# Block-diagonal keys for one score matmul a step, and separate semaphores in a routed mixture

## The chip, the cores and the metric

The kernel runs on one core of a Trainium2 chip. The metric is device time in microseconds (us) of the whole program, lower is better; times of a kernel are medians over several runs. The core has TensorE (PE in the profile), which multiplies matrices into PSUM, VectorE (DVE), ScalarE (ACT), GpSimd (POOL) and SyncE (SP). All five run their own instruction streams and wait for each other by semaphores. In this kernel SP issues all plain DMAs and POOL the indirect ones.

## The reference

Four layers follow each other on 16 sequences of 512 tokens and 256 features, in float32, each with a residual: an attention with a compressive memory, a mixture of experts, then the two that matter here. The third is a windowed attention with 16 heads of 16 features, beside a linear recurrence and a perceptron, cut to its core:

```
h = layernorm(x); q, k, v = heads(h @ WQ + bQ), heads(h @ WK + bK), heads(h @ WV + bV)
scores = einsum('bhqd,bhkd->bhqk', q, k) / sqrt(16)
allowed = (diff >= 0) & (diff < 128)          # diff = query position - key position
attn = softmax(where(allowed, scores, -inf))
ao = einsum('bhqk,bhkd->bhqd', attn, v)
x1 = x + g * (ao @ WO + bO) + (1 - g) * ssm_out
out = x1 + gelu(layernorm(x1) @ W1 + b1) @ W2 + b2
```

The fourth is a mixture of 8 experts in which each of the 8192 tokens goes to one expert, the one with the largest logit:

```
logits = x @ gate_w.T; sel = argmax(logits); rw = sigmoid(max(logits))
for e in range(8):
    xs = x * (rw * (sel == e))[:, None]
    out = out + (xs @ w_up[e].T) * silu(xs @ w_gate[e].T) @ w_down[e].T
```

## The kernel before

`network` calls four phases in turn, each with its own weights, tiles and semaphores; an engine barrier stands between them. Matrix products in float32 are done as three fp32r matmuls of high and low halves (`three`, lines 72 to 74).

**Attention, `attn1_phase`.** It goes through the 16 sequences one at a time (`body(it)` on each engine). For a sequence it computes queries and keys by feature (`queries_keys`), values and gates, then spreads them: `spread_qk(j)` multiplies by a 0/1 matrix so that slot j of `q4` and `k4` holds two heads, one in partitions 0 to 63 and one in 64 to 127. A head has 16 features, kept four times, for the products of high and low halves: 64 rows. ACT copies the query slots out of PSUM (`q4_copy`), DVE the key slots (`k4_copy`, line 1813). Slots 0 to 2 are made during the perceptron of the sequence before, slots 3 to 7 in the first steps; from slot 3 on all use one bank for queries and one for keys, so the matmuls of slot j+1 wait for the copies of slot j.

The attention itself has 32 steps (`NS`) of two heads and one block of 128 queries; the first eight score 128 keys, the others 256. A step's work is spread over engines: TensorE writes the mask into a bank of `s_ps` with a bf16 matmul (line 2041) and adds the scores, one matmul a head on 64 rows (line 2045). DVE takes the negated maximum (`maxima`, 1833), ACT two exponentials with their sums (1658), DVE the reciprocals (1838), POOL multiplies (`normalise`, 1575), TensorE transposes the probabilities (2057, three steps later), ACT copies them (1669), TensorE multiplies by the values (2077, two steps later still). `s_ps` has two banks and `prob` four buffers. The order within a step on TensorE is: scores(n), spread of slot n+4 if there is one, transposes(n-3), values(n-5).

Other work is placed by hand between the steps: on POOL `add_bias` at steps 4, 7, 10, 13 (the first waits for `gate_scale`, at step 6 on DVE), `inverse_deviations` of the next sequence at 16, `mix` at 18 and 26 and `mix_end` at 20 and 28; on DVE `state_lo` at 11, `norm` at 12, `hn_of` at 20; on TensorE `mix` (output projection, 14 matmuls) after steps 17, 25 and 33. Then follow the next sequence's projections and the perceptron, whose operands are the tiles `h2T_hl` and `ff_hl`.

**Routed mixture, `top1_phase`.** For each sequence the router's chain normalises, transposes, takes logits, chooses an expert and finds a place in that expert's region of `sorted_rows` in device memory; POOL writes the rows there with indirect DMAs (2380). Each engine starts with a wait for all seven loads, two of which are the experts' weights of 2 and 1 MB. `plan` on DVE then works out which blocks of 128 rows belong to which expert. POOL fills the rest of each region's last block with blank rows, by eight indirect DMAs (2392) after the plan. SP waits for plan, scatters and blanks, and loads the 71 blocks (2357), which the expert's matmuls work through.

The lines of a step's scores are:

```
r4 = slice(j % 2 * 4 * DH1, (j % 2 + 1) * 4 * DH1)
for h in range(2):
    slot = 2 * (j // 2) + h
    last = nc.tensor.matmul(s_ps[:, n % 2, h, keys_of(i)], q4[r4, slot, i * P:(i + 1) * P], k4[r4, slot, keys_], ...)
```

Of the kernel before, what the change touches and what calls it, by code (L numbers as in the profile page):

```python
# [1305 lines left out]
def attn1_phase(nc, x, out, wqk_d, wvg_d, bw_d, cw_d, wo_d, w1_d, w2_d, spread_d, cols_d, rows_d, b1_d, a_d, window_d, half_d, ident_d):  # L1306
# [7 lines left out]
    with ExitStack() as ctx:  # L1314
# [9 lines left out]
        def halves(nm, shape):  # L1324
            return [sb(f"{nm}_{h}", shape, F32R) for h in ("hi", "lo")]
# [67 lines left out]
        k4 = sb("k4", [P, PAIRS1, SEQ], F32R)  # L1393
# [18 lines left out]
        h2T_hl = halves("h2T", [P, DC, SEQ])  # L1412
# [3 lines left out]
        ff_hl = halves("ff", [P, 2, SEQ])  # L1416
# [26 lines left out]
        q_in_psum = sem("q_in_psum")  # L1443
        qhi_ready = sem("qhi_ready")
# [56 lines left out]
        def head_of(j, h):  # L1501


            return 4 * (j // 2) + 2 * h + j % 2
# [253 lines left out]
        def _(dve):  # L1758
            order = Order(dve, dve_order)
            link = order.link  # L1760
            nc.vector.memset(v[:].rearrange("p t h e -> p (t h e)"), 0.0)
            dve.wait_ge(const_in, 16 * CONSTS)
# [47 lines left out]
            def k4_copy(it, j):  # L1810
                dve.wait_ge(k4_in_psum, it * PAIRS1 + j + 1)
                after(dve, s_ready, it * NS)
                nc.vector.tensor_copy(k4[:, j], k4_ps[j]).then_inc(k4_ready, 1)
# [149 lines left out]
        def _(pe):  # L1963
# [65 lines left out]
            def scores(it, n):  # L2029
                i, j = divmod(n, PAIRS1)  # L2030
                G = it * NS + n
                if n < PAIRS1:
                    pe.wait_ge(q4_ready, it * PAIRS1 + 2 * (n // 2) + 2)
                    pe.wait_ge(k4_ready, it * PAIRS1 + 2 * (n // 2) + 2)
# [7 lines left out]
                r4 = slice(j % 2 * 4 * DH1, (j % 2 + 1) * 4 * DH1)  # L2042
                for h in range(2):
                    slot = 2 * (j // 2) + h
                    last = nc.tensor.matmul(s_ps[:, n % 2, h, keys_of(i)], q4[r4, slot, i * P:(i + 1) * P], k4[r4, slot, keys_], start=False, stop=(h == 1), skip_group_check=True)  # L2045
# [154 lines left out]
def top1_phase(nc, src, dst, wgu_d, wd_d, gate_d, ident_d, half_d, tri_d, table_d):  # L2200
# [4 lines left out]
    CAP = N  # L2205
# [8 lines left out]
    with ExitStack() as ctx:  # L2214
# [17 lines left out]
        TABLE = 2 * NE1 + NSEQ * T + NB + NSEQ * T + 1  # L2232
        table = sb("table", [P, TABLE])
        cuts = list(itertools.accumulate([0, NE1, NE1, NSEQ * T, NB, NSEQ * T, 1]))
        falling, region_base, ids, block_no, fills, row_no = (table[:, a:b] for a, b in zip(cuts, cuts[1:]))
# [32 lines left out]
        rest = sb("rest", [P, NE1])  # L2268
# [60 lines left out]
        LOADS = 7  # L2329
# [4 lines left out]
        def _(sp):  # L2334
# [5 lines left out]
            for dst_, src_ in ((gate[:], gate_d), (ident[:], ident_d), (half[:], half_d), (tri[:], tri_d), (table[:], table_d), (wgu_raw[:], wgu_d), (wd_raw[:], wd_d)):  # L2340
                sp.dma_start(dst_, src_).then_inc(loaded, 16)
            for s in range(1, min(RING, NSEQ)):
                load(s)
            sp.wait_ge(ready, 1)
# [3 lines left out]

            sp.wait_ge(planned, 1)
# [12 lines left out]
        def _(pool):  # L2362
# [27 lines left out]
            pool.wait_ge(planned, 1)  # L2390
            for e in range(NE1):
                nc.gpsimd.indirect_dma_start(  # L2392
                    out=sorted_rows[:, :], out_offset=bass.IndirectOffsetOnAxis(ap=rest_i[:, e:e + 1], axis=0),
                    in_=blank[:, :], in_offset=None, bounds_check=(e + 1) * CAP - 1, oob_is_err=False).then_inc(rest_blanked, 16)
# [7 lines left out]
        def _(act):  # L2402
# [18 lines left out]
            for s in range(NSEQ + 1):  # L2421
# [6 lines left out]
                if s == 1:  # L2428
                    act.wait_ge(loaded, 16 * LOADS)
# [34 lines left out]
        def _(dve):  # L2464
# [52 lines left out]
            def plan():  # L2517

                link(nc.vector.tensor_tensor(count[:], fill[:, T], region_base, ALU.subtract))
                nc.vector.tensor_scalar(rest[:], fill[:, T], row_no, None, ALU.add)  # L2520
                link(nc.vector.tensor_tensor(over[:], count[:].unsqueeze(2).to_broadcast([P, NE1, NSEQ * T]), fills.unsqueeze(1).to_broadcast([P, NE1, NSEQ * T]), ALU.is_gt))
                nc.vector.tensor_copy(rest_i[:], rest[:])
# [202 lines left out]
def ffn1_layout(gate_w, w_gate, w_up, w_down):  # L2725
# [6 lines left out]
        one(np.arange(NE1, 0, -1)), one(np.arange(NE1) * (NSEQ * SEQ)), np.arange(tiles)[None, :] * P + np.arange(P)[:, None],  # L2732
        one(np.arange(tiles + NE1 - 1)), one(np.arange(tiles) * P), np.arange(P)[:, None]], 1).astype(f32)
# [63 lines left out]
```

## Time and profile before

| what | value |
|---|---|
| median of 3 runs | 4847.79 us (4845.15 to 4848.94) |
| the profiled execution | 4853.39 us, its span 4851.6 us |
| busy: PE, DVE, ACT, POOL | 4193, 2997, 2460, 2320 us |
| granted TensorE clock, mean | 0.95 of full speed |
| attention of layer 1, from its first loads | about 2657 to 4527 us, of it 2722 to 4525 at clock 1.00 |
| routed mixture | from 4530 us; router to 4711 at clock 0.50, blocks after it at 0.94 |

Busy time is the time in which an engine had an instruction in work; matmuls are pipelined, so their durations overlap, and the start of one to the start of the next says more than the duration. In a timeline a row merges neighbouring instructions of one line (x4), and the bracket says how long the engine was idle before and what ended it.

### The profile page before, as it was taken

What the parts mean: (1) busy time and instruction counts of PE and PEld (TensorE: products, weight loads), DVE (VectorE), ACT (ScalarE), POOL (GpSimd) and SP (SyncE); (2) the same over time, 40 slices, a digit from 0 to 9 for tenths busy, and PEclk for the clock granted to TensorE, in tenths of its full rate; (3) what the DMA queues carried; (4) which work ended last, traced back from release to release, by engine and by line L of the source; (5) the groups of instructions that cost most, each with busy time, mean ns of one, the idle gap of its engine ahead of it and who ended that gap; (6) DMA issues with size and microseconds to landing.
All of it is one profiled execution on the core that took longest, in us unless ns stands there. A gap on an engine that the chain in (4) does not pass through costs nothing. (4 is left out here: it accounts for less than half of the span.)

```text
span 4851.6 us, 148816 instructions
## 1 busy us (share of the span) xinstructions
PE 4193.3 (86%) x61140; PEld 3297.0 (68%) x61140; DVE 2996.8 (62%) x7226; ACT 2459.7 (51%) x5553; POOL 2319.7 (48%) x2391
## 2 busy tenths in 40 slices
PE   3888888889888886888887699999999999999568
PEld 2776777677667775777776467677666666666557
DVE  3777777777776765777776555555555555554446
ACT  3545555555454442323232566666666666666336
POOL 4666656666676630000000455555555555555365
PEclk8999999999999998999999899999999999999659
DMA  2212222222222111000001000000000000000234
GB/s 83 56 47 60 64 50 51 68 58 50 55 66 51 43 43 53 18 26 18 26 18 50 24 10 10 10 10 10 14 15 10 10 10 10 10 10 6 87 120 125
DMA packets 152048, 188.15 MB, mean 39 GB/s; under 512 B 28253, under 2 KB 112352, under 8 KB 149984
## 3 DMA queue, kind: packets, MB, share of 16 engines
q1 hardware_dynamic: 144528, 160.98, 12.3%
q0 software_dynamic: 6864, 17.99, 1.0%
q8 instruction: 465, 7.62, 0.7%
q14 instruction: 191, 1.56, 0.1%
HBM read 68.48 MB, written 44.19 MB: 23 GB/s over the span
## 5 line engine op out<-in xcount | busy, mean ns | idle before, releaser
L1575 POOL TENSOR_TENSOR c_prob<-c_prob,c_inv 128x512 f32<-128x512 f32 (+1 forms) x512 | 481.0, 948 | 595.2 <-DVE c_inv L1838 585.1
L1658 ACT ACTIVATE c_prob<-c_s_ps,c_nmax 128x256 f32<-128x256 f32 (+1 forms) x1024 | 455.5, 456 | 222.4 <-DVE c_nmax L1833 221.5
L1833 DVE TENSOR_REDUCE c_nmax<-c_s_ps 128x2 f32<-128x512 f32 (+1 forms) x512 | 317.1, 620 | 357.3 <-PE c_s_ps L2045 340.3
L848 POOL TENSOR_TENSOR a_swap<-a_swap,a_sin 128x512 f32<-128x512 f32 x128 | 204.1, 1595 | 540.4 <-DMA a_swap<-a_raw 540.4
L212 POOL TENSOR_TENSOR b_var<-b_mv,b_eps 128x4 f32<-128x4 f32 x16 | 8.5, 533 | 696.7 <-DVE b_mv L304 696.6
L889 ACT COPY a_raw<-a_w_ps 128x512 f32<-128x512 f32 x256 | 150.3, 587 | 329.8 <-PE a_w_ps L74 329.7
L2057 PE MATMUL c_t_ps<-c_ident,c_prob 128*128 128x128 f32 x1792 | 305.9, 287 | 13.3 <-POOL c_prob L1575 11.7
L1669 ACT COPY c_pT<-c_t_ps 128x512 f32<-128x512 f32 (+1 forms) x512 | 277.9, 543 | 48.2 <-PE c_ab_ps L2077 48.2
L1170 PE MATMUL a_w_ps<-a_mem,a_sT 64*32 64x65 f32 x14848 | 216.2, 226 | 94.5 <-issue 91.0
L252 ACT ACTIVATE b_s_sb<-b_gu_ps 128x512 f32<-128x512 f32 x144 | 86.1, 598 | 369.1 <-PE b_gu_ps L74 369.1
L1170 PEld LDWEIGHTS a_w_ps<-a_mem,a_sT 64*32 64x32 f32 x14848 | 170.5, 106 | 146.0 <-issue 125.8
L72 PE MATMUL b_y_ps<-b_wd_hi,b_h_hi 128*128 128x256 f32 x576 | 176.9, 307 | 94.2 <-DVE b_acc L406 47.3
L72 PE MATMUL a_w_ps<-a_xT_hi,a_wqk_hi 128*128 128x512 f32 x512 | 233.4, 456 | 18.7 <-DVE a_x_ln L968 11.3
L2045 PE MATMUL c_s_ps<-c_k,c_q 64*128 64x256 f32 (+1 forms) x1024 | 247.5, 322 | 0.0
L72 PE MATMUL b_gu_ps<-b_xT_hi,b_wgu_hi 128*128 128x512 f32 x576 | 234.3, 407 | 10.7 <-DVE b_xT_lo L373 10.7
L2057 PEld LDWEIGHTS c_t_ps<-c_ident,c_prob 128*128 128x128 f32 x1792 | 188.7, 140 | 80.0 <-POOL c_prob L1575 15.6
L1874 DVE TENSOR_TENSOR c_ff_lo<-c_ff,c_ff_hi 128x512 fp32r<-128x512 f32 x128 | 88.5, 692 | 248.3 <-ACT c_ff_hi L1699 248.3
L73 PE MATMUL b_gu_ps<-b_xT_hi,b_wgu_lo 128*128 128x512 f32 x576 | 232.7, 404 | 0.0
L74 PE MATMUL b_gu_ps<-b_xT_lo,b_wgu_hi 128*128 128x512 f32 x576 | 230.0, 399 | 0.0
L2045 PEld LDWEIGHTS c_s_ps<-c_k,c_q 64*128 64x128 f32 x1024 | 150.8, 184 | 106.9 <-issue 93.1
L73 PE MATMUL a_w_ps<-a_xT_hi,a_wqk_lo 128*128 128x512 f32 x512 | 217.4, 425 | 2.8 <-issue 2.8
L74 PE MATMUL a_w_ps<-a_xT_lo,a_wqk_hi 128*128 128x512 f32 x512 | 216.4, 423 | 3.0 <-issue 2.8
(403 smaller groups left out, 13744.0 us busy)
## 6 DMA issues: line engine op xcount, KB each, us to landing
a_swap<-a_raw SPq DMA_DIRECT2D x1024, 64.0 KB
d_xb<-sorted_rows SPq DMA_DIRECT2D x71, 130.0 KB
a_x_ln<-x SPq DMA_DIRECT2D x128, 64.0 KB, 2.1
a_acc<-x SPq DMA_DIRECT2D x64, 128.0 KB, 2.8
after_attn<-a_acc SPq DMA_DIRECT2D x64, 128.0 KB, 2.5
b_x_in<-after_attn SPq DMA_DIRECT2D x16, 512.0 KB, 4.5
after_ffn<-b_acc SPq DMA_DIRECT2D x16, 512.0 KB, 3.2
c_x_in<-after_ffn SPq DMA_DIRECT2D x16, 512.0 KB, 4.6
```

The costliest lines, as they stand in the source:

```text
L72: nc.tensor.matmul(out, w[0], x[0], start=start, stop=False, **options)
L73: nc.tensor.matmul(out, w[1], x[0], start=False, stop=False, **options)
L74: return nc.tensor.matmul(out, w[0], x[1], start=False, stop=stop, **options)
L848: nc.gpsimd.tensor_tensor(q_sw, q_sw, table(sin), ALU.mult)
L889: (rawq_ready, rawk_ready)[a].by(nc.scalar.copy(raw[:, m % 3, a], bank))
L1170: ins = nc.tensor.matmul(into[s * SEG:(s + 1) * SEG, r, j], sT[d, (n // T * T + j) % (2 * PU), a, tok], mem[d, s, j], start=True, stop=True)
L1575: nc.gpsimd.tensor_tensor(p, p, inv[:, n % 4].unsqueeze(2).to_broadcast([P, 2, KB])[:, :, keys_of(i)], ALU.mult).then_inc(norm_ready, 1)
L1658: last = nc.scalar.activation(prob[:, n % 4, h, keys_of(i)], s_ps[:, n % 2, h, keys_of(i)], ACT.Exp, bias=nmax[:, n % 4, h:h + 1], accum_o ...
L1669: nc.scalar.copy(pT[:, n % 2, :, b[0]:2], t_ps[:, n % 2, :, b[0]:2]).then_inc(pT_ready, 1)
L1833: nc.vector.tensor_reduce(nmax[:, n % 4], s_ps[:, n % 2, :, keys_of(i)], AX.X, ALU.max, negate=True).then_inc(max_ready, 1)
L2045: last = nc.tensor.matmul(s_ps[:, n % 2, h, keys_of(i)], q4[r4, slot, i * P:(i + 1) * P], k4[r4, slot, keys_], start=False, stop=(h == 1), ...
L2057: last = nc.tensor.transpose(t_ps[:, n % 2, h, b], prob[:, n % 4, h, b * P:(b + 1) * P], ident[:])
```

## The change

In the attention, `k4` gets a second axis of two and is kept block-diagonally: the first head's keys lie in partitions 0 to 63 of half 0, the second's in partitions 64 to 127 of half 1, the rest is zero, written once at the start of the phase. One matmul on 128 rows scores both heads. `k4_copy` becomes two copies of 64 partitions. A step takes heads 2j and 2j+1 of slot j, and waits only for its own slot. To make room, `h2T_hl` lies in four slots of `q4` and `ff_hl` in `hT_hl`. In the mixture the weights get a semaphore of their own and are loaded after the first sequences; the blanks become eight plain DMAs of 128 rows on SP, issued when `fill` is known, into regions that are 128 rows longer.

```diff
-        k4 = sb("k4", [P, PAIRS1, SEQ], F32R)
+        k4 = sb("k4", [P, PAIRS1, 2, SEQ], F32R)
-        h2T_hl = halves("h2T", [P, DC, SEQ])
+        h2T_hl = [q4[:, PAIRS1 - 2 * DC + DC * k:PAIRS1 - DC + DC * k] for k in range(2)]
-        ff_hl = halves("ff", [P, 2, SEQ])
+        ff_hl = hT_hl
-            return 4 * (j // 2) + 2 * h + j % 2
+            return 2 * j + h
+            nc.vector.memset(ff[:].rearrange("p a b -> p (a b)"), 0.0).then_inc(zeroed, 1)
+            dve.wait_ge(zeroed, 1)
+            for half_, other in ((slice(P // 2, P), 0), (slice(0, P // 2), 1)):
+                for j in range(0, PAIRS1, 2):
+                    nc.vector.tensor_copy(k4[half_, j:j + 2, other], ff[half_])
-                nc.vector.tensor_copy(k4[:, j], k4_ps[j]).then_inc(k4_ready, 1)
+                nc.vector.tensor_copy(k4[0:P // 2, j, 0], k4_ps[j][0:P // 2])
+                nc.vector.tensor_copy(k4[P // 2:P, j, 1], k4_ps[j][P // 2:P]).then_inc(k4_ready, 1)
-                    pe.wait_ge(q4_ready, it * PAIRS1 + 2 * (n // 2) + 2)
-                    pe.wait_ge(k4_ready, it * PAIRS1 + 2 * (n // 2) + 2)
+                    pe.wait_ge(q4_ready, it * PAIRS1 + n + 1)
+                    pe.wait_ge(k4_ready, it * PAIRS1 + n + 1)
-                r4 = slice(j % 2 * 4 * DH1, (j % 2 + 1) * 4 * DH1)
-                for h in range(2):
-                    slot = 2 * (j // 2) + h
-                    last = nc.tensor.matmul(s_ps[:, n % 2, h, keys_of(i)], q4[r4, slot, i * P:(i + 1) * P], k4[r4, slot, keys_], start=False, stop=(h == 1), skip_group_check=True)
+                last = nc.tensor.matmul(s_ps[:, n % 2, :, keys_of(i)], q4[:, j, i * P:(i + 1) * P], k4[:, j, :, keys_], start=False, stop=True, skip_group_check=True)
...
-    CAP = N
+    CAP = N + P
-            for dst_, src_ in ((gate[:], gate_d), (ident[:], ident_d), (half[:], half_d), (tri[:], tri_d), (table[:], table_d), (wgu_raw[:], wgu_d), (wd_raw[:], wd_d)):
+            for dst_, src_ in ((gate[:], gate_d), (ident[:], ident_d), (half[:], half_d), (tri[:], tri_d), (table[:], table_d)):
                 sp.dma_start(dst_, src_).then_inc(loaded, 16)
             for s in range(1, min(RING, NSEQ)):
                 load(s)
+            for dst_, src_ in ((wgu_raw[:], wgu_d), (wd_raw[:], wd_d)):
+                sp.dma_start(dst_, src_).then_inc(weights_in, 16)
...
+            sp.wait_ge(counts_known, 1)
+            for e in range(NE1):
+                at = sp.value_load(rest_i[0:1, e:e + 1], min_val=0, max_val=REGIONS - P)
+                sp.dma_start(sorted_rows[bass.ds(at, P)], blank[:]).then_inc(rest_blanked, 16)
             sp.wait_ge(planned, 1)
...
-            pool.wait_ge(planned, 1)
-            for e in range(NE1):
-                nc.gpsimd.indirect_dma_start(
-                    out=sorted_rows[:, :], out_offset=bass.IndirectOffsetOnAxis(ap=rest_i[:, e:e + 1], axis=0),
-                    in_=blank[:, :], in_offset=None, bounds_check=(e + 1) * CAP - 1, oob_is_err=False).then_inc(rest_blanked, 16)
...
-                    act.wait_ge(loaded, 16 * LOADS)
+                    act.wait_ge(weights_in, 32)
...
+                nc.vector.tensor_copy(rest_i[:], fill[:, T]).then_inc(counts_known, 1)
                 link(nc.vector.tensor_tensor(count[:], fill[:, T], region_base, ALU.subtract))
-                nc.vector.tensor_scalar(rest[:], fill[:, T], row_no, None, ALU.add)
...
-                nc.vector.tensor_copy(rest_i[:], rest[:])
```

## Rows read from the trace of the kernel before

The columns of the first group are: stretch, its length, then busy us (and instructions) of PE, PE's weight loads, DVE, ACT and POOL, the granted clock, DMA share and GB/s.

**Rows 1.** Busy time by engine in four stretches of one sequence (us, instructions).

```profile
3289.26:3300.07 10.81, 10.78 (x56) 6.87 (x56) 7.33 (x21) 8.27 (x37) 3.03 (x6) 1.00 0.31 98
3300.07:3316.35 16.28, 15.18 (x105) 8.49 (x105) 10.26 (x29) 12.53 (x48) 14.15 (x17) 1.00 0.01 2
3316.35:3354.15 37.80, 37.05 (x295) 24.34 (x297) 19.52 (x44) 27.62 (x91) 29.06 (x35) 1.00 0.00 1
3354.15:3401.90 47.75, 46.53 (x284) 38.60 (x281) 22.12 (x44) 23.66 (x37) 17.54 (x21) 1.00 0.01 2
```

**Rows 2.** Timeline of TensorE over one step: start us, duration, instructions.

```profile
3347.65 0.39 PE L2041 MATMUL c_s_ps<-c_maskb,c_identb 128*128 128x512 bf16 x1
3347.97 0.50 PE L2045 MATMUL c_s_ps<-c_k,c_q 64*128 64x256 f32 x2
3348.40 0.66 PE L2057 MATMUL c_t_ps<-c_ident,c_prob 128*128 128x128 f32 x4
3348.99 0.64 PE L2077 MATMUL c_ab_ps<-c_pT,c_v 128*32 128x128 f32 x8
3349.56 0.66 PE L1970 MATMUL c_ab_ps<-c_ident,c_ff 128*128 128x128 f32 x4
3350.05 0.38 PE L2041 MATMUL c_s_ps<-c_maskb,c_identb 128*128 128x512 bf16 x1
```

**Rows 3.** Timeline of TensorE in the tail.

```profile
3360.80 0.38 PE L2091 MATMUL c_c_ps<-c_cw_lo,c_state_hl 64*128 64x256 f32 x1
3361.11 0.39 PE L72 MATMUL c_c_ps<-c_wo_hi,c_aoT_hi 128*128 128x256 f32 x1
...
3363.30 0.39 PE L72 MATMUL c_ab_ps<-c_hT_hi,c_wqk_hi 128*128 128x512 f32 x1
3363.53 0.39 PE L73 MATMUL c_ab_ps<-c_hT_hi,c_wqk_lo 128*128 128x512 f32 x1
```

**Rows 4.** Timeline of DVE: key copies 3, 4 and 5.

```profile
3289.61 0.68 DVE L1813 CAST c_k<-c_ab_ps 128x512 fp32r<-128x512 f32 x1
...
3291.12 0.69 DVE L1813 CAST c_k<-c_ab_ps 128x512 fp32r<-128x512 f32 x1 [0.49 <-PE c_ab_ps L2015]
...
3292.73 0.69 DVE L1813 CAST c_k<-c_ab_ps 128x512 fp32r<-128x512 f32 x1 [0.59 <-PE c_ab_ps L2015]
```

**Rows 5.** Timeline of POOL: first bias, and its longest gap.

```profile
3300.07 0.73 POOL L1567 TENSOR_TENSOR c_t<-c_gate,c_rows 128x256 f32<-128x256 f32 x1 [1.26 <-DVE c_gate L1853]
...
3341.24 1.04 POOL L1575 TENSOR_TENSOR c_prob<-c_prob,c_inv 128x512 f32<-128x512 f32 x1 [3.01 <-DVE c_inv L1838]
```

**Rows 6.** Group of DVE by line and form: count, busy us, mean ns.

```profile
L1853 DVE TENSOR_SCALAR c_gate<-c_gate 128x1024 f32<-128x1024 f32 x16 | 10.8, 674 | 0.0
```

**Rows 7.** Timeline of DVE at the start of attention.

```profile
2684.05 1.76 DVE L1761 MEMSET c_v<- 128x2048 f32 x1 [0.78 <-PEq L1341]
2688.89 0.23 DVE L1764 CAST c_identb<-c_ident 128x128 bf16<-128x128 f32 x1 [3.07 <-DMA c_window<-attn_window_d]
```

**Rows 8.** Routed mixture: timelines, the chain (4705.30), one DMA issue (us to landing).

```profile
4533.19 0.52 SPq L2341 DMA_DIRECT2D d_wgu_raw<-ffn_wgu_d  x1
...
4535.67 0.28 DVE L2482 BATCH_NORM_AGGREGATE d_mv<-d_stats 128x2 f32<-128x6 f32 x3
...
4544.42 0.20 POOL L2370 TENSOR_TENSOR d_var<-d_mv,d_eps 128x4 f32<-128x4 f32 x1 [13.97 <-DMA d_wd_raw<-ffn_wd_d]
...
4563.83 3.59 ACT L2430 CAST d_wgu_hi<-d_wgu_raw 128x4096 fp32r<-128x4096 f32 x1
...
4684.84 0.17 DVE L2515 CAST d_index<-d_spot 128x4 int32<-128x4 f32 x1 [0.53 <-DVE d_spot L2514]
...
4705.30 2.68 DMA sorted_rows<-d_blank,d_rest_i
...
4709.10 20.73 SPq L2357 DMA_DIRECT2D d_xb<-sorted_rows  x18
...
d_table<-ffn_table_d SPq DMA_DIRECT2D x1, 108.0 KB, 2.6
```

More of the change, by code:

```diff
@@ L1443, in attn1_phase @@
         q_in_psum = sem("q_in_psum")
+        zeroed = sem("zeroed")
         qhi_ready = sem("qhi_ready")
@@ L2231, in top1_phase @@
         tri = sb("tri", [P, P])
-        TABLE = 2 * NE1 + NSEQ * T + NB + NSEQ * T + 1
+        TABLE = 2 * NE1 + NSEQ * T + NB + NSEQ * T
         table = sb("table", [P, TABLE])
-        cuts = list(itertools.accumulate([0, NE1, NE1, NSEQ * T, NB, NSEQ * T, 1]))
-        falling, region_base, ids, block_no, fills, row_no = (table[:, a:b] for a, b in zip(cuts, cuts[1:]))
+        cuts = list(itertools.accumulate([0, NE1, NE1, NSEQ * T, NB, NSEQ * T]))
+        falling, region_base, ids, block_no, fills = (table[:, a:b] for a, b in zip(cuts, cuts[1:]))
         ones = sb("ones", [P, P])
@@ L2267, in top1_phase @@
         first_i = sb("first_i", [P, NB], I32)
-        rest = sb("rest", [P, NE1])
         rest_i = sb("rest_i", [P, NE1], I32)
@@ L2328, in top1_phase @@
         pool_order = sem("pool_order")
-        LOADS = 7
+        weights_in = sem("weights_in")
+        counts_known = sem("counts_known")
+        LOADS = 5
         block = ctx.enter_context(nc.Block())
@@ L2731, in ffn1_layout @@
     table = np.concatenate([
-        one(np.arange(NE1, 0, -1)), one(np.arange(NE1) * (NSEQ * SEQ)), np.arange(tiles)[None, :] * P + np.arange(P)[:, None],
-        one(np.arange(tiles + NE1 - 1)), one(np.arange(tiles) * P), np.arange(P)[:, None]], 1).astype(f32)
+        one(np.arange(NE1, 0, -1)), one(np.arange(NE1) * (NSEQ * SEQ + P)), np.arange(tiles)[None, :] * P + np.arange(P)[:, None],
+        one(np.arange(tiles + NE1 - 1)), one(np.arange(tiles) * P)], 1).astype(f32)
     return dict(wgu_d=wgu, wd_d=w_down.transpose(2, 0, 1).reshape(P, -1), gate_d=by_chunks(gate_w.T).reshape(P, DC, NE1),
```

## Prediction

> **What bounds the kernel now.** I read the page by slices first and then cut the span into stages. The change touches the third phase (attention of layer 1, 2722 to 4525 us) and the fourth (routed mixture). One sequence of attention takes 112.64 us, and its four stretches are in [rows 1]: the spread stretch (keys and queries spread over rows, steps 0 to 5), the bias stretch (steps 6 to 14), the long stretch (steps 15 to 31) and the tail. TensorE is busy for 109.5 of the 112.6 us, so it is the bound. POOL is the one to watch: 14.15 of 16.28 us in the bias stretch, 29.06 of 37.80 in the long one. ACT has 27.62 there.
>
> The timeline of TensorE gives the price of a step [rows 2], start to start: mask 0.32, the two score matmuls 0.43, four transposes 0.59, eight value matmuls 0.57, together 1.91 us. These are longer than streaming needs. [rows 3] tell why: full-tile matmuls (128*128) of 512 columns follow each other every 0.23 us with their weight loads hidden, while a 64*128 matmul of only 256 columns takes 0.31 us before the next full-tile one begins. So a change between a 64-row and a 128-row tile costs a drained array and an exposed load. The mask, the scores and the transposes have two such changes. The last transposes of [rows 2], followed by a full-tile matmul, take 0.49 instead of 0.59.
>
> **The change, part by part.**
>
> *One score matmul.* 1024 matmuls of 64 rows become 512 of 128 rows and twice the columns, and the sequence mask, scores, transposes is then full-tile throughout. Mask 0.32 to 0.23, scores 0.43 to 0.23, transposes 0.59 to 0.49: 0.39 us a step, 1.91 to 1.52. Bounds: nothing, if the load is not hidden behind the bf16 mask (no row shows a bf16 matmul followed by a full-tile fp32r one; the opposite order is shown by the mask after transposes); 0.41 if the mask streams at 512 columns in 0.213 us. I take 0.39. The Trainium skill ("TensorE: Matmul & The Clock Gate", The mechanism) says that a weight load overlaps running matmuls only when the row group differs. By that the merged matmul would gain nothing; the 0.23 us spacing of full-tile matmuls here speaks against it.
>
> *Two key copies instead of one.* Each `k4_copy` becomes two copies of 64 partitions with 512 elements. Time follows the elements of a partition, so each costs 0.69 us as the one does now [rows 4]. Copies 0 to 2 of the next sequence lie between `ff_lo` and `result_of` with over 0.7 us of idle time each, at nothing. Copies 3 to 7 lie in a chain: the spread matmuls of j+1 write the bank that copy j reads. In [rows 4] copy 3 ends at 3290.29 and copy 4 begins 0.83 us later; that loop is 0.83 + 0.69 = 1.52 us, just under the 1.61 us that TensorE's own work sets. With two copies it is 0.83 + 1.38 = 2.21 us and becomes the bound. Four intervals: 4 x (2.21 - 1.61) = 2.4, plus the last copy's own 0.69: 3.1 us. `maxima(4)` is queued behind copy 7 on DVE and waits as long; `gate_scale`, two steps on, gets 0.2 to 0.3 back from faster steps. The stretch grows by 2.9 us. Bounds: 1.5, if half the loop's 0.83 hides, and 4.
>
> *What POOL then does.* `add_bias(0)` waits for `gate_scale` [rows 5], so the bias stretch starts 2.9 us late. In it POOL idles for only 2.13 us, of which some 1 us is dispatch between its instructions. I take back 1.2 us (bounds 0.5 and 2.1), although nine steps on TensorE would give 3.5. In the long stretch TensorE alone would give 17 x 0.39 = 6.6 us. POOL's work of 29.06 us stays; of its 8.74 us idle, the 3.01 before one normalisation [rows 5] is the time in which TensorE runs `mix(1)`, and of that 2.5 remain; dispatch between linked instructions keeps 1.2, and two normalisations that wait for a step's maxima 0.5 each. 29.1 + 4.7 = 33.8, so 4.0 us gained (bounds 2 and 6.6). `hn_of`, over 3 us on DVE, delays one `maxima` in that stretch, but TensorE is waiting for POOL at that time. The tail has no score steps and, with TensorE bound on matmuls that don't change, stays.
>
> Per sequence: +2.9 - 1.2 - 4.0 = -2.3 us; 16 sequences: -36.8 us.
>
> *Priced at nothing.* The weaker waits before scores 0 to 7 (the copy that each waited for had ended before TensorE came to it); the other pairing of heads (same instructions, other quarters of the same bank); `ff_hl` and `h2T_hl` in the place of other tiles (the readers of the old content stand earlier in TensorE's order, and no wait is added). If this order doesn't cover one, a wait shows at `ff_hi`.
>
> *Filling the keys with zeros.* On DVE before the phase: a memset of 1024 elements, half of 1.76 us, and eight copies of 1024 elements. The nearest row, 128x1024 in SBUF, is 0.67 us [rows 6]; I take it. 0.9 + 5.4 + 0.1 = 6.4 us. DVE idles for 3.07 us before the constants [rows 7]; then it would come to the first statistics 1.9 us later than now. All of it is on the path to the first transposes. Upper bound, at 1.2 us a copy (two-input form of that size): 6.2; lower 1.5.
>
> *Weights with a semaphore of their own.* POOL waits until 4544.42 for the last weights, though the statistics it needs end at 4535.95, and the small tables, issued before 4533.19 with 2.6 us to landing, are there by 4535.8 [rows 8]. The routing chain then begins at 4536.0: -8.4 us. ACT's weight casts move from 4563.8 to 4555.4. The weights, 3 MB, take 11.2 us from issue now; five sequences of 0.5 MB in front of them add 9.3 at that rate, so they land at 4553.7, in time. Bounds: -6 and -8.4.
>
> *Blanks.* Today the eight indirect blanks follow the plan on POOL; the last lands at 4707.98 and the first block load is issued at 4709.10 [rows 8]. Now SP issues them once `fill` is known, at about 4685.1. SP's block loads, with the same value load and issue, came 1.15 us apart: 8 x 1.15 = 9.2, and 2.7 to landing: 4697.0. The plan itself ends at 4695.6 and the last scatter lands at 4695.8, so the blanks are last and block loads start 11.0 us earlier. Bounds: -8 (slower issue among POOL's scatters) and -12.4 (plan and scatter last).
>
> *Sum* against the profiled run (4853.39 us, span 4851.6): -36.8 + 1.9 - 8.4 - 11.0 = -54.3 us, that is 4799. The median shown is 5.6 us lower; 4847.8 - 54.3 = 4793.5 us.
>
> **Rivals.**
>
> *A, POOL gives more.* If the gap at `mix(1)` and the dispatch gaps overlap with faster steps, the long stretch gains 6 and the bias stretch 1.7: -4.8 a sequence, -76.8, and with the rest (-17.5) 4753. For it: 8.74 us idle on POOL. Against: 29.06 us don't shrink.
>
> *B, attention breaks even.* DVE's two adjacent blocks (`state_lo`, `norm`, 3 us) and `hn_of` delay maxima when a step has only 1.52 us; two more microseconds a sequence are lost, and only the mixture gains: 4847.8 - 17.5 - 5 = 4825.
>
> *C, the load is not hidden* (the skill's rule, or the bf16 mask in front): load 0.1, stream 0.23, drain 0.1 make 0.43 us, what two matmuls take now. Then only the longer key chain stays: 16 x 2.9 = +46.4, with the rest 4847.8 + 46.4 - 17.5 = 4877, slower. It decides from the point where the merged matmul's slot is over 0.3 us.
>
> *D, POOL is no limit:* 11 less 2.9 us a sequence, -130 - 17.5 = 4700.
>
> **How the numbers follow.** Forecast 45%, A 25%, B 18%, C 8%, D 4%. The range goes from A (4753, with its own spread down to 4745) to B's upper end, 4840; outside remain C, D and edges, under 2 in 10. The forecast's own range is 4775 to 4812. Within 0.2% (9.7 us) one can't tell it from no change: faster means under 4838. Forecast, A, D and most of B: 0.87; same 0.04; slower, C and a little of B: 0.09.
>
> **What would show it.** One full-tile matmul with 512 columns in the group of scores, its slot 0.23 us, and the transposes' load issued during it. Key copies of 64x512 in pairs of 0.69 us, the spread stretch near 13.7 us, the bias stretch near 15.1, the long one near 33.8 with POOL over 85% busy, TensorE's waits for POOL several times today's. POOL's first instruction of the mixture 8 us after the tables, and no POOL blanks. The prediction is wrong if the slot stays at 0.43, if a 64-partition copy is not 0.69 us, or if POOL's normalisations change in length.

## The result and the profile after

The changed kernel takes 4837.66 us (median of 20 runs, 4816.45 to 4846.41) against 4845.65 us for the kernel before in the same comparison. The ratio is 0.9968, with a 95% interval of 0.9952 to 0.9983: 15.5 us faster, between 8 and 23. The ratio weighs all the runs, and four long runs of the kernel before (4862 to 4901 us) weigh in it; the two medians are only 8.0 us apart. The forecast was 54.3 us faster. The profiled execution has a span of 4828.2 us.

Here are the four stretches of one sequence again, the columns as in [rows 1]:

```profile
3296.71:3310.64 13.93, 9.33 (x52) 5.32 (x54) 11.64 (x27) 8.54 (x37) 3.03 (x6) 1.00 0.26 76
3310.64:3326.25 15.61, 12.94 (x93) 6.99 (x94) 10.11 (x30) 12.45 (x48) 14.07 (x17) 1.00 0.00 1
3326.25:3361.54 35.29, 32.51 (x275) 22.38 (x279) 19.66 (x44) 27.32 (x91) 28.92 (x36) 1.00 0.01 1
3361.54:3409.36 47.82, 46.58 (x285) 38.66 (x282) 24.20 (x48) 23.67 (x37) 17.52 (x21) 1.00 0.00 1
```

Against [rows 1] the spread stretch is 3.12 us longer, the bias stretch 0.67 and the long stretch 2.51 us shorter, the tail 0.07 longer. The sum is 112.65 us against 112.64: attention gains nothing. TensorE's busy time fell from 109.5 to 101.4 us, so it now waits 11 us a sequence. The view of waits, from 2750 to 4480 us, tells for whom (instruction, releaser: total us, times, longest):

```profile
PE c_t_ps L2060 <- POOL c_prob L1575: 68.7, 78, 1.4
PE c_ab_ps L2021 <- DVE c_k L1819: 48.9, 60, 0.9
PE c_s_ps L2047 <- ACT c_prob L1658: 21.7, 60, 0.6
```

**The merged matmul did what it was to do.** TensorE's timeline, one step and the next mask (PEld are its weight loads):

```profile
3333.89 0.39 PE L2047 MATMUL c_s_ps<-c_maskb,c_identb 128*128 128x512 bf16 x1
3333.93 0.58 PE L2048 MATMUL c_s_ps<-c_k,c_q 128*128 128x512 f32 x1
3334.35 0.60 PE L2060 MATMUL c_t_ps<-c_ident,c_prob 128*128 128x128 f32 x4
3334.88 0.64 PE L2080 MATMUL c_ab_ps<-c_pT,c_v 128*32 128x128 f32 x8
3335.45 0.39 PE L2047 MATMUL c_s_ps<-c_maskb,c_identb 128*128 128x512 bf16 x1
```
```profile
3333.89 0.20 PEld L2048 LDWEIGHTS c_s_ps<-c_k,c_q 128*128 128x128 f32 x1
3334.14 0.58 PEld L2060 LDWEIGHTS c_t_ps<-c_ident,c_prob 128*128 128x128 f32 x4
```

Mask and score matmul together have a slot of 0.46 us, twice the 0.23 us of a full-tile matmul of 512 columns [rows 3], and a step is 1.56 us instead of 1.91 [rows 2]. The score matmul's weight load runs beside the mask matmul and costs nothing. The Trainium skill ("TensorE: Matmul & The Clock Gate", The mechanism) has a line by which a load overlaps running matmuls only when the row group differs; the paragraph at its head also lets a load into a background weight buffer be pulled ahead. Here both matmuls use all rows and the load overlaps, so the measurement decides against that line.

**The key copies** are two of 0.68 and 0.69 us in a loop of 2.21 us, as forecast (timeline of DVE):

```profile
3299.26 0.68 DVE L1818 CAST c_k<-c_ab_ps 64x512 fp32r<-64x512 f32 x1 [0.37 <-PE c_ab_ps L2021]
3299.96 0.69 DVE L1819 CAST c_k<-c_ab_ps 64x512 fp32r<-64x512 f32 x1
3300.68 0.42 DVE L1839 TENSOR_REDUCE c_nmax<-c_s_ps 128x2 f32<-128x256 f32 x1
3301.49 0.68 DVE L1818 CAST c_k<-c_ab_ps 64x512 fp32r<-64x512 f32 x1 [0.38 <-PE c_ab_ps L2021]
```

**Where the long stretch loses.** The first fence is DVE's timeline, the second POOL's, the third TensorE's, all of the changed kernel:

```profile
3335.23 3.41 DVE L1787 TENSOR_SCALAR c_ff<-c_x_in,c_mv,c_lnt 128x256 f32<-128x256 f32 x4
3338.57 0.68 DVE L1839 TENSOR_REDUCE c_nmax<-c_s_ps 128x2 f32<-128x512 f32 x1
3339.17 0.15 DVE L1844 RECIPROCAL c_inv<-c_psum 128x2 f32<-128x2 f32 x1
```
```profile
3337.46 1.04 POOL L1575 TENSOR_TENSOR c_prob<-c_prob,c_inv 128x512 f32<-128x512 f32 x1
3339.39 1.04 POOL L1575 TENSOR_TENSOR c_prob<-c_prob,c_inv 128x512 f32<-128x512 f32 x1 [0.90 <-DVE c_inv L1844]
...
3345.63 1.04 POOL L1575 TENSOR_TENSOR c_prob<-c_prob,c_inv 128x512 f32<-128x512 f32 x1 [0.71 <-DVE c_inv L1844]
3349.31 1.04 POOL L1575 TENSOR_TENSOR c_prob<-c_prob,c_inv 128x512 f32<-128x512 f32 x1 [2.64 <-DVE c_inv L1844]
```
```profile
3338.55 0.66 PE L2060 MATMUL c_t_ps<-c_ident,c_prob 128*128 128x128 f32 x4 [0.92 <-POOL c_prob L1575]
...
3340.35 0.39 PE L2047 MATMUL c_s_ps<-c_maskb,c_identb 128*128 128x512 bf16 x1 [0.58 <-ACT c_prob L1658]
...
3359.33 0.66 PE L2060 MATMUL c_t_ps<-c_ident,c_prob 128*128 128x128 f32 x4 [0.70 <-POOL c_prob L1575]
```

`hn_of` holds DVE for 3.4 us. Two operations stand behind it. The reciprocals of the step before come only at 3339.17, so POOL idles for 0.90 us before their normalisation. The maximum of the next step comes at 3338.57, its exponentials are late, and the mask at 3340.35 waits 0.58 us for their bank. TensorE's other wait, 0.92 us at 3338.55, is for the normalisation of 3337.46, which POOL began as soon as its operations of `mix` were done: that one is POOL's own work and not `hn_of`. The gap at `mix(1)` is 2.64 us (3.01 in [rows 5]).

**The mixture** (first fence POOL's timeline, second SP's):

```profile
4544.27 0.20 POOL L2380 TENSOR_TENSOR d_var<-d_mv,d_eps 128x4 f32<-128x4 f32 x1 [6.58 <-DVE d_mv L2487]
```
```profile
4537.59 0.36 SPq L2341 DMA_DIRECT2D d_rows<-after_attn  x1
...
4682.33 8.53 SPq L2358 DMA_DIRECT2D sorted_rows<-d_blank  x8
4695.96 105.33 SPq L2367 DMA_DIRECT2D d_xb<-sorted_rows  x71
```

POOL begins 6.7 us behind the first load instead of 14.1 [rows 8], and the first block load is issued 158.4 us behind it instead of 178.8: 20.4 us earlier, where 19.4 were forecast. What SP waits for ahead of the block loads, from 4675 to 4700 us:

```profile
SPq L2192 <- DMA sorted_rows<-d_rows,d_index: 2.4, 1, 2.4
SPq L2192 <- DMA sorted_rows<-d_blank: 1.6, 1, 1.6
```

It waits 1.6 us for the blanks and then 2.4 us more for the last scatter. The forecast had the blanks last.

**The start.** In the table of windows, columns as above, TensorE loses its clock in the first sequence:

```profile
2715.00:2725.00 10.00, 9.16 (x40) 6.96 (x38) 5.83 (x12) 1.37 (x3) 0.00 (x0) 1.00 0.00 0
2725.00:2735.00 10.00, 7.54 (x18) 3.82 (x16) 5.78 (x9) 5.16 (x10) 0.00 (x0) 0.59 0.00 0
2735.00:2745.00 10.00, 7.76 (x27) 4.25 (x26) 7.78 (x17) 4.78 (x19) 1.68 (x3) 0.73 0.00 0
```

From the first transposes (2701.91) to the first store (2846.73) it takes 144.8 us; the kernel before takes 139.8 and has its full clock from 2708 us on. So attention as a whole lost some 5 us, besides the zero fill. The lower clock is only a part of them. In the first sequence all eight key copies stand in the loop, not five: the seven intervals between them take 18.0 us here and 11.7 in the kernel before. At 2.21 us each they would take 15.5, so the lower clock costs 2.6 us there, and the copies cost some 1.4 us more than in a later sequence (estimates from these intervals). Some 1.2 us are lost ahead of them, where the clock rises 11.1 us after the first transposes instead of 8.5. The fill itself took

```profile
2687.90 5.01 DVE L1766 CAST c_k<-c_ff 64x1024 fp32r<-64x1024 f32 x8
```

and, measured from the memset of `v` to the first transposes, delays them by 1.4 us (16.88 against 15.46; forecast 1.9).

In sum, by the two traces: mixture -20.4, fill +1.4, first sequence +5.1, the other fifteen -0.2; -14.1 us, beside -15.5 by the ratio and -8.0 by the medians. The spans differ by 23.4 us because the phases ahead of attention took 1.0 us more here, and the time behind the first block load was 132.2 us against 142.5 in the trace of before. The latter is scatter: the run of the attention edits alone, which has the old mixture, took 132.7.

### The profile page after: what moved, and what is told of

Read it like the earlier page. It is cut to its first block and busy times, and to the rows that moved or that the text cites. A ratio compares the mean times of both kernels' runs of the same rounds, so it can differ in the third digit from the quotient of the medians.

```text
span 4828.2 us, 147864 instructions
## 1 busy us (share of the span) xinstructions
PE 4069.7 (84%) x60532; PEld 3223.2 (67%) x60628; DVE 3098.1 (64%) x7362; ACT 2455.8 (51%) x5553; POOL 2304.5 (48%) x2383
## 3 DMA queue, kind: packets, MB, share of 16 engines
q1 hardware_dynamic: 145680, 162.05, 12.4%
## 5 line engine op out<-in xcount | busy, mean ns | idle before, releaser
L2060 PE MATMUL c_t_ps<-c_ident,c_prob 128*128 128x128 f32 x1792 | 289.7, 278 | 76.5 <-POOL c_prob L1575 71.3
L2060 PEld LDWEIGHTS c_t_ps<-c_ident,c_prob 128*128 128x128 f32 x1792 | 207.4, 141 | 177.8 <-POOL c_prob L1575 127.6
L2048 PE MATMUL c_s_ps<-c_k,c_q 128*128 128x512 f32 (+1 forms) x512 | 271.5, 530 | 5.2 <-ACT c_prob L1658 5.2
L1880 DVE TENSOR_TENSOR c_hT_lo<-c_ff,c_hT_hi 128x512 fp32r<-128x512 f32 x128 | 88.5, 692 | 227.2 <-ACT c_hT_hi L1699 226.7
L1658 ACT ACTIVATION_READ_ACCUMULATOR c_prob<-c_s_ps,c_nmax 128x1 f32 x1024 | 221.8, 217 | 0.0
```

Source lines behind the costliest of these rows:

```text
L1658: last = nc.scalar.activation(prob[:, n % 4, h, keys_of(i)], s_ps[:, n % 2, h, keys_of(i)], ACT.Exp, bias=nmax[:, n % 4, h:h + 1], accum_o ...
L2048: last = nc.tensor.matmul(s_ps[:, n % 2, :, keys_of(i)], q4[:, j, i * P:(i + 1) * P], k4[:, j, :, keys_], start=False, stop=True, skip_gro ...
L2060: last = nc.tensor.transpose(t_ps[:, n % 2, h, b], prob[:, n % 4, h, b * P:(b + 1) * P], ident[:])
```

## The experiments

"A sequence" below is the distance of two stores of `c_res` in the trace. In the kernel before 14 of them lie between 112.58 and 112.70 us, and in most experiments the shortest ones do, so a sequence measures far finer than the total time. Sequences with a fall of the granted clock are counted apart; "undisturbed" means without one. Runs e3 to e11 have one execution each, so their sequences are compared and not their times. (Where a kernel leaves out part of the computation, the routing differs too, and only attention is compared.)

### One part at a time

> The kernel before with only the edits of the attention phase. Theory (the traces' account: attention gained nothing, the first sequence lost about 5 us, the zero fill costs 1.4): one sequence takes 112.7 us as in the changed kernel, against 112.6 before, and the time is 5 to 8 us above the kernel before. Rival (the two traces' sequences are alike by chance, and attention gives the forecast -2.3 us a sequence less 1.9 for the fill): 35 us below. In both the routed mixture keeps its old distance of 178.7 us from its first load to its first block load.

> The kernel before with only the edits of the routed mixture. Theory: from the first load of the mixture to its first block load 158.4 us as in the changed kernel, against 178.7 before, so 20 us below the kernel before (forecast 19.4), and nothing more. The profiled run of the changed kernel also ran its block loads 10.3 us faster; if that belongs to the edits, the time is 30 us below; if it is scatter from run to run, 20.

The edits are those of the diff, the one time up to `attn1_phase`'s end, the other time the mixture's alone. Attention only: 112.67 us a sequence, 144.9 us to the first store, ratio 1.0014 (1.0001 to 1.0028), that is 6.8 us slower. Mixture only: 112.63 us a sequence, 139.9 us to the first store, 156.5 us to the first block load, ratio 0.9962 (0.9948 to 0.9976), 18.4 us faster. (Over the traces of all kernels, the old mixture takes 175.4 to 178.8 us to the first block load and the new one 156.2 to 159.3, so about 2 of the 20.4 us above are scatter.) The theory holds twice: all of the gain is the mixture's, and the block-diagonal scoring made the kernel slightly slower. The forecast's 35 us for attention is refuted.

### The price of the key copies

```diff
-                nc.vector.tensor_copy(k4[0:P // 2, j, 0], k4_ps[j][0:P // 2])
-                nc.vector.tensor_copy(k4[P // 2:P, j, 1], k4_ps[j][P // 2:P]).then_inc(k4_ready, 1)
+                nc.vector.tensor_copy(k4[0:P // 2, j, 0], k4_ps[j][0:P // 2]).then_inc(k4_ready, 1)
...
```

(The part that is no longer copied is filled with zeros once at the start.)

> The changed kernel with the second key copy of every pair left out (the second head of each step meets keys of zero, so its scores are only the mask). Theory (the loop of copy and spread matmul sets the spread stretch): copies in the spread stretch 1.6 us apart instead of 2.21, the stretch 10.8 to 11.2 us instead of 13.9, and one sequence 109.7 us instead of 112.7. Rival (what is won there is lost to POOL in the bias stretch): the spread stretch falls by 3 but one sequence only by 1.5, to 111.2.

A sequence takes 108.87 us, 3.75 less than in the changed kernel and 0.8 less than the theory had; the rival (what is won is lost to POOL) does not hold. Masks of steps 0 to 3, timeline of TensorE:

```profile
3260.74 0.27 PE L2048 MATMUL c_s_ps<-c_maskb,c_identb 128*128 128x256 bf16 x1
...
3262.36 0.28 PE L2048 MATMUL c_s_ps<-c_maskb,c_identb 128*128 128x256 bf16 x1
...
3263.86 0.28 PE L2048 MATMUL c_s_ps<-c_maskb,c_identb 128*128 128x256 bf16 x1
...
3265.37 0.28 PE L2048 MATMUL c_s_ps<-c_maskb,c_identb 128*128 128x256 bf16 x1
```

They are 1.5 to 1.6 us apart. The spread stretch shrinks to 10.2 us, and the distance from there to `mix(0)` is the same 18.0 us in both: what the copies cost reaches the end undiminished. It is also the measure of the merged matmul: without the second copy it brings 112.63 - 108.87 = 3.76 us a sequence. The two cancel. The forecast had +2.9 and -5.2; measured against the same base they are +3.1 and -3.1 (0.65 of the 3.75 is what the faster steps give in the spread stretch when it isn't held by the copies).

### Who takes the rest in the long stretch

```diff
-                        if n == 20:
-                            hn_of(it + 1)
+                        if n in (20, 21, 22, 23):
+                            hn_of(it + 1, (n - 20,))
```

> The changed kernel with the four operations of hn_of, over 3 us in one block on DVE, issued one a step at steps 20 to 23. Theory of the DVE block (its delay of maxima makes TensorE wait 0.92 and 0.58 us): the long stretch falls from 35.3 to 33.8 us, one sequence to 111.2. Rival, the forecast's premise (TensorE is waiting for POOL there anyway, the block hides): one sequence stays at 112.7, within 0.2. A block that only changes its place would give 112.2.

> The kernel before with hn_of spread over steps 20 to 23. In the changed kernel that gave 0.9 us a sequence where TensorE kept its full clock. The forecast's premise is that the block hides in the kernel before: one sequence stays at 112.6, within 0.2. If it always cost, because of the wait of 0.65 us before one mask, the sequence falls by 0.6 to 0.9.

In the changed kernel the shortest sequences fall to 111.75 us, 0.9 less (the theory had 1.5); 10 of 14 take 0.4 to 0.9 us more, since the clock falls in them. In the kernel before, the same edit gives 111.89, 0.75 less. So the block of `hn_of` costs in both kernels. The forecast's sentence that TensorE is waiting for POOL at that time was half right: the wait of 0.92 us for POOL is still there with `hn_of` spread, and the mask's wait of 0.58 us, which the sentence left out, is gone (timeline of TensorE, the spread kernel):

```profile
3105.60 0.66 PE L2062 MATMUL c_t_ps<-c_ident,c_prob 128*128 128x128 f32 x4 [0.94 <-POOL c_prob L1575]
```

As the block costs both kernels about the same, it does not explain why the change gained less.

```diff
-                    if n in (4, 7, 10, 13):
-                        add_bias(it, (n - 4) // 3)
```

> The changed kernel without add_bias, that is without 8 operations of POOL in the bias stretch of each sequence (the gated bias is missing from the result). Theory (POOL sets the bias stretch): steps 6 to 14 go at TensorE's pace, the nine steps come 3 to 4 us sooner, one sequence near 109.5 us. Rival (the key copies and DVE's blocks set it): less than 1 us, one sequence 112.

> The kernel before, also without add_bias. If POOL already held TensorE back in the kernel before, one sequence falls by over 0.5 us from 112.64; if only the changed kernel is bound by POOL there, it stays within 0.3. The difference to the same omission in the changed kernel is what the change would give in attention if POOL had room: with POOL as the taker of the gain, the changed kernel is 2.5 to 3 us a sequence faster here; if other waits took it, the two stay within 0.5.

Undisturbed, 111.02 and 111.80 us a sequence: -1.6 and -0.83. In the changed kernel that is half of what the theory had (109.5 us) and more than the rival's (112): neither holds. The expectations named 2.5 to 3 us of difference or under 0.5; it is 0.78. POOL's bias work takes 0.8 us from the change, no more. (That is for four operations of 0.84 us in the mean and four of 0.73, 6.3 us of POOL's work.)

```diff
-                link(nc.gpsimd.tensor_tensor(t1[:], gate[:, t], t1[:], ALU.mult))
-                link(nc.gpsimd.tensor_tensor(t1[:], t1[:], mixed[:, 0], ALU.add))
+                if t > 1:
+                    link(nc.gpsimd.tensor_tensor(t1[:], gate[:, t], t1[:], ALU.mult))
+                    link(nc.gpsimd.tensor_tensor(t1[:], t1[:], mixed[:, 0], ALU.add))
```

> The changed kernel with the gate's multiply and the add after it left out of mix for token tiles 0 and 1: 4 operations of 0.8 us less on POOL in the long stretch of each sequence (the result lacks the gating there). Theory of the forecast (POOL's amount of work sets the long stretch): one sequence falls by 2 to 3 us from 112.6. Rival (TensorE waits there for single late steps behind hn_of and for the way through DVE, ACT and POOL, not for POOL's amount): by less than 0.6.

Undisturbed, 110.83 us: 1.8 less for 3.2 us of POOL's time (four operations of 0.73 us and the gaps between them). That is nearer to the forecast's 2 to 3 than to the rival's 0.6: POOL's amount does bound the long stretch, though not all of it. The kernel before wasn't run with the same omission, so how much of this the change itself brought is not shown.

```diff
-                    if n == 6:
-                        gate_scale(it)
```
```diff
                 if more:
                     k4_copy(it + 1, 2)
+                    gate_scale(it + 1)
...
```

> The changed kernel with gate_scale moved from step 6 into the tail of the sequence before, behind key copy 2, so that POOL's bias work need not wait for it. Theory (POOL's late start decides the bias stretch): POOL's first bias operation comes 1 to 2 us sooner and one sequence falls to 111.5 to 112.0, less 0.7 given back if DVE's operation in the tail delays result_of. Rival (POOL is bound by its steps there): 112.7 to 113.4.

Undisturbed, 112.30 us, 0.3 less. TensorE's waits for POOL fall from 68.7 to 53.9 us in all, but a new one of 11.6 us stands in front of the masks, for `result_of`, which now comes 0.7 us later. Moving the operation onto another tight stretch gave most of it back, as the theory's last clause had it.

### A way out for the key copies

```diff
-... if j < HELD else ab_ps[:, 1] for j in range(PAIRS1)]
+... if j < HELD or j % 2 == 0 else ab_ps[:, 1] for j in range(PAIRS1)]
```

(`spread_qk` then waits for the copy before last, and `mix(0)` for all eight.)

> The changed kernel with the spread keys of copies 3 to 7 written alternately into two PSUM banks, so that TensorE doesn't wait for the copy just before. Theory (the 2.21 us are a loop of 0.83 us of handover and 1.38 us of copies): now DVE's own work of 1.97 us a copy (two copies, one maximum, one reciprocal) sets it; the stretch falls by 4 times 0.24, 1.0 us, one sequence to 111.7. Rival (DVE's work is the limit in both): nothing, 112.7.

Undisturbed, 111.18 us a sequence: 1.4 less. The copies follow each other without a gap (timeline of DVE). From pair to pair it takes 1.76, 1.75, 1.95 and 1.95 us, in the changed kernel four times 2.21:

```profile
3283.57 0.67 DVE L1818 CAST c_k<-c_ab_ps 64x512 fp32r<-64x512 f32 x1
3284.26 0.69 DVE L1819 CAST c_k<-c_ab_ps 64x512 fp32r<-64x512 f32 x1
3284.98 0.17 DVE L1844 RECIPROCAL c_inv<-c_psum 128x2 f32<-128x2 f32 x1
3285.18 0.42 DVE L1839 TENSOR_REDUCE c_nmax<-c_s_ps 128x2 f32<-128x256 f32 x1
3285.52 0.67 DVE L1818 CAST c_k<-c_c_ps 64x512 fp32r<-64x512 f32 x1
```

DVE is now the bound there, as the theory says. The gain is 1.4 and not the theory's 1.0, because no reciprocals stand between the first three pairs yet: the four intervals take 7.4 instead of 8.8 us.

### The granted clock where TensorE waits

With `hn_of` spread, one of the slower sequences looks like this (table of windows; the granted clock is the third number from the right):

```profile
3294.00:3296.00 2.00, 1.44 (x6) 0.74 (x6) 1.75 (x5) 1.17 (x6) 0.61 (x1) 1.00 0.00 0
3296.00:3298.00 2.00, 1.39 (x6) 1.02 (x6) 1.45 (x4) 1.21 (x5) 0.61 (x1) 0.71 0.00 0
3298.00:3300.00 2.00, 1.36 (x7) 1.00 (x5) 1.92 (x6) 0.65 (x3) 0.64 (x2) 0.50 0.00 0
3300.00:3302.00 2.00, 1.97 (x10) 1.12 (x10) 0.42 (x3) 1.82 (x10) 1.16 (x2) 0.50 0.00 0
3302.00:3304.00 2.00, 2.00 (x14) 0.97 (x12) 1.46 (x5) 1.20 (x6) 0.88 (x2) 0.58 0.00 0
3304.00:3306.00 2.00, 1.37 (x11) 0.55 (x8) 0.76 (x2) 1.48 (x8) 1.92 (x4) 1.00 0.00 0
```

The spread stretch, in which TensorE waits 0.8 us before each pair of key matmuls, goes before; then the clock is at its lower level of the two (1.2 GHz) for some 7 us; in other sequences it is there for 3.4 us. Filling this wait:

```diff
-                    for half_ in range(2):
+                    for half_ in (0, 1, 0, 1) if a == 0 and j > HELD else (0, 1):
```

> The changed kernel with hn_of spread, as before, and in the spread stretch each pair of query spread matmuls from copy 4 on issued twice: 2 matmuls of 0.23 us more in the time in which TensorE waits 0.8 us for the key copies. Theory (the granted clock falls where TensorE waits much): no sequence has a granted clock under 0.97 behind its spread stretch, all take 111.7 us, where 10 of 14 took 112.2 to 112.7, and the first sequence loses its 5 us. Rival (the clock falls by chance, or by the state of the chip): as many dips as without.

All 14 sequences take 111.72 to 111.78 us; not one falls. In the first sequence a fall remains (0.63 from 2715 to 2725), and against the theory it gets back only 0.5 of its 5 us (143.4 from the first transposes to the first store, 143.9 without the fill); its first four pairs are not filled. The theory holds for the other sequences: the same kernel, with two more matmuls in each wait whose result is thrown away, has a mean of 111.75 instead of 112.31 us, and the unfilled kernel with less `mix`, run beside it, fell in 9 of 14. The waits alone do not decide it, though: the changed kernel, with the same waits and `hn_of` in a block, fell in only one of its 14 sequences, and with the attention edits alone also in one. What else has a part in it is not shown.

### All that helped, together

`hn_of` spread, the keys in two banks, and the statistics of the next sequence (`norm`) issued one tile at a time at steps 9, 10, 12 and 13 instead of in a block at step 12; with and without the fill.

> The changed kernel with all that gave something: spread keys in two banks, hn_of over steps 20 to 23, and the statistics of the next sequence over steps 9 to 14. Undisturbed gains were 1.4 and 0.9 us a sequence, the third was not tried alone. Theory (they add): 110.2 us a sequence where the clock stays, some 0.5 more on average for its dips; with the first sequence and the mixture's 20 us that is 50 to 60 us below the kernel before, ratio 0.988 to 0.990. Rival (POOL's amount of work takes part of it back): 111 us a sequence and a ratio of 0.991 or more.

> The same with the query spread matmuls from copy 4 on issued twice, as in the run that had no dips. With two banks TensorE's own work between two key copies becomes 1.61 + 0.46 = 2.07 us, over DVE's 1.97. Theory (dips come from waiting and cost more than the fill): no dips, a few tenths more in each undisturbed sequence, and the same mean or 0.3 less, a time within 5 us of the unfilled one. Rival (the dips weigh nothing): 4 x 0.1 x 16 = 6 us slower than unfilled.

Combined: 109.22 us a sequence undisturbed, 4770.19 us, ratio 0.9865 (0.9831 to 0.9899). Filled: 109.22 as well, no fall, 4769.89 us, ratio 0.9867 (0.9834 to 0.99). The two parts that were tried alone add up to 112.62 - 1.44 - 0.87 = 110.3; the last 1.1 us are then left for the statistics, which were not tried alone, so this share rests on a subtraction. The unfilled kernel had only 2 falls in 14, so the fill is worth nothing here and its extra matmuls cost nothing either, where a few tenths a sequence were expected. Both beat the kernel before by 64 to 65 us and the change as made by some 50.

### What is the change's own share of that?

The kernel before with the new mixture and with DVE's work spread in the same way, but with the old scoring and one key copy:

> The kernel before with the new mixture, hn_of spread and the statistics spread, but the old two score matmuls and one key copy: the combined kernel without the change of attention. Theory (spreading DVE's blocks is worth the same to both ways of scoring, and the merged matmul with its key copies in two banks is worth 1.4 us more): 110.9 us a sequence from 111.9 with hn_of alone, a ratio near 0.990. Rival (once DVE's blocks are gone the old scoring has no waits left and the new one has them, so the statistics give nothing here): 111.9 us a sequence, ratio 0.993. Other rival: as fast as the combined kernel, 109.3, so that the merged matmul is worth nothing.

Undisturbed sequences take 111.45 us; so with the waits removed, the new scoring is worth 2.2 us a sequence (109.22). With the old scoring the statistics gave 0.4 us (111.89 to 111.45), so spreading DVE's two blocks is worth 1.2 us there and some 2.0 with the new scoring. But the time is 4880.81 us (median of 9 runs, 4837.63 to 4942.67), slower than the kernel before. The ratio is 1.0059 (1.0025 to 1.0093); it leaves out the two longest runs, and the median of the other seven is 4862.94. The kernel before scatters by 22 us in the same comparison (4827.14 to 4848.73), this one by 105. None of the three expectations had that. The windows say what happened (parts of the second sequence):

```profile
2820.00:2840.00 20.00, 19.88 (x128) 17.27 (x127) 7.01 (x13) 11.47 (x17) 0.00 (x0) 1.00 0.00 1
2840.00:2850.00 10.00, 10.00 (x54) 6.30 (x53) 6.37 (x19) 8.53 (x36) 3.36 (x6) 1.00 0.35 107
2850.00:2860.00 10.00, 9.28 (x40) 4.36 (x38) 4.20 (x13) 5.74 (x23) 6.42 (x10) 0.62 0.00 1
2860.00:2900.00 40.00, 40.00 (x178) 23.83 (x179) 11.98 (x35) 19.64 (x61) 22.00 (x28) 0.50 0.00 1
...
2930.00:2940.00 10.00, 10.00 (x59) 6.30 (x58) 4.95 (x10) 5.00 (x14) 3.12 (x3) 0.61 0.01 2
```

TensorE was busy for 29.9 of the 30 us ahead of it, and then runs at the lower level for 85 us (2852 to 2938); this sequence takes 147.8 us. Four of 14 sequences are so disturbed, by falls of 85, 61, 34 and 61 us, together by 103 us. The kernel before with only `hn_of` spread had two such (61 us each, the sequences 137.5), and its one run took 4867.92 us, where the kernel before took 4818.6 beside it. Its TensorE is busy 97% of undisturbed attention (386.5 of 400 us), that of this kernel 98% (392.5), that of the combined kernels 92 and 94%, and in these no fall of over 7 us was seen from the first store up to the end of the last sequence. At that end, where TensorE idles half of the time, the clock falls for 14 to 21 us in these kernels and in the kernel before (4486 to 4504 us, so that its attention is not at 1.00 up to 4525). Busy share alone doesn't settle it: the kernel before, with 97.4% (389.5 of 400), has no long fall ahead of that either.

## Why the prediction was wrong, point by point

- **The price of a step** (1.91 to 1.52 us): right, 1.56; 0.35 us saved, not 0.39. Rival C, the load not hidden, did not occur.
- **The key copies** (0.69 each, a loop of 2.21, the stretch +2.9): right, +3.1.
- **What POOL then does in the bias stretch** (-1.2): -0.67, POOL idle for 1.54 us instead of the 1 I left it.
- **The long stretch** (-4.0): this is the step that failed; -2.5. I took POOL's 29.1 us of work and added 4.7 of idle time: 2.5 at `mix(1)`, 1.2 of dispatch, and twice 0.5 for late maxima. POOL's work was 28.9, the gap 2.64, dispatch 1.2; the late normalisations cost 2.55 instead of 1.0 (0.90 behind `hn_of`, then 0.71, 0.51, 0.23 and 0.20). So the mis-sized term is this waiting of POOL for late reciprocals, 1.55 us too little. The sentence that `hn_of` hides because TensorE waits for POOL saw one wait (0.92 us, which is there) and missed the other: POOL and the next mask wait behind `hn_of`, and spreading it gave 0.9 us in the changed kernel and 0.75 in the kernel before. Also, TensorE runs 15 score matmuls in that stretch and not 17: with 0.35 us each, the steps alone would give 5.2 us and not 6.6.
- **Sum of a sequence** (-2.3): 0.0. The two errors, 0.5 and 1.5 us, times 16 are 32 of the 39 us by which the forecast missed; the first sequence is 5 more. So the call "faster" came true only through the mixture: some 7 us were lost in attention, where 35 were to be won. In result it was rival B: attention breaks even and only the mixture gains (its 4825 against 4832 by the ratio). In kind it was B only in part: DVE's blocks do delay the steps, but spreading them gave the kernel before 1.2 us of the 2.0 as well, so they account for some 0.8 us of the missing gain. I had given it 18%, and should have given more: with +2.9 and -5.2 close to each other, an error of a third in the second term takes the whole gain.
- **First sequence:** +5.1 us, priced at nothing. The clock that TensorE lost between its key copies (2.6 us), the three further copies in the loop (1.4) and the later rise of the clock at the start (1.2) were in no term.
- **Zero fill** (+1.9): +1.4. The copies of 1024 elements took 5.0 us together, 5.4 forecast.
- **Weights' semaphore** (-8.4) **and blanks** (-11.0): together -20.4 by the trace, and -18.4 by time with the mixture's edits alone. POOL began 7.4 us earlier, 1.0 less than forecast, and the rest came to 13.0 instead of 11.0; that the sum fits so well is in part luck. The eight blank DMAs took 8.53 us to issue (forecast 9.2), and not they but the last scatter was last: the forecast's bound of -12.4 ("plan and scatter last") was the case that came.
- **Edits priced at nothing** (relaxed waits, head pairing, shared buffers): no new wait at `ff_hi` or at scores 0 to 7 other than for the key copies. Right.

What stays open: how the remaining waits for POOL (some 4 us a sequence even with one key copy, 5 in the combined kernel) divide between POOL's amount and the way through maximum, exponential and normalisation; a deeper pipeline of steps wasn't tried. And why the clock falls for 34 to 85 us where TensorE is hardly idle isn't known: the two kernels with the old scoring and DVE's work spread had it, the two with the new scoring and the same spreading had not, and the three traces with the old scoring and no spreading had not. The cause wasn't isolated.

## What to carry to other kernels

When one engine's work shrinks, count the engines that feed it step by step: a block of 3.4 us on an engine that is 56% busy in its stretch costs a pipeline with steps of 1.6 us some 0.9 us, and spreading two such blocks over the steps was worth 2 us a sequence (with the key copies in two banks) where the clever matmul with its copies was worth nothing. When a gain on the bound and a cost on the feeding path are of like size, the forecast's sign hangs on the smaller terms, so test the edit with the cost left out first. And look at the granted clock of each stretch: work removed from TensorE can come back as a lower clock, and a kernel with fewer waits can lose more to the clock than it wins.

## What the hardware showed that was not expected

- TensorE's granted clock falls from its upper to its lower level for 3 to 7 us behind a spread stretch with waits of 0.8 us, at a cost of 0.4 to 2.1 us in a sequence; in the first sequence it falls for 13.7 us, at a cost of some 2.6. With the waits filled with two unneeded matmuls of 0.23 us each it did not fall in any of 14 sequences, where it had fallen in 10. The Trainium skill ("TensorE: Matmul & The Clock Gate", Part 1) says that activity is what keeps the clock up; these rows agree.
- The other kind of fall, 34 to 85 us at 0.50 with TensorE busy throughout, is not covered by that rule. It cost 14 to 36 us each time, came twice in one trace and four times in another, and made a kernel with 1.2 us less in each undisturbed sequence 0.6% slower in total.
- A bf16 matmul followed by a full-tile fp32r one costs nothing for the change of type: with 512 columns each, the two take 0.46 us together, as two fp32r ones do.
